# GpSimd's weight splits in a two-layer language-model tower, written in pieces of 512 columns

### Which function is being tuned?

```python
h = L0_tok_ref(x, Wq, Wk)                             # one-hot + positions, 4 attention layers
h = h + L0_attn_ref(layernorm(h), Wr, Wk, Wv, Wo, ...)   # RWKV, 16 heads of 128: scan over time
h = h + L0_ffn_ref(layernorm(h), w1, b1, w2, b2)         # ternary weights, 2048 wide, gelu
h = h + L1_attn_ref(layernorm(h), Wq, Wk, Wv, Wo)        # MoBA attention, 16 heads of 128
h = h + L1_ffn_ref(layernorm(h), lut, gate_idx, up_idx, down_idx)  # weights from a table of 16

# inside the two attention blocks, and for the products of every block
p = jax.nn.softmax(qk, axis=-1); o = jnp.einsum('bhst,bthd->bshd', p, v)
state = state * w + k * v; out = (state_before + u * k * v) * r
```

### What was edited?

Each of the two operations of a split is written as a loop over pieces of 512 columns (`CH`): four for a piece of 2048 columns, two for one of 1024. All rounding pieces come first, then the wait for the last of them, then the subtracting pieces. The semaphores are raised by the last piece of each loop, so what other engines see keeps its count and order.

```diff
         def split(pool, k, before, dst, nth, n=PW):
 
             wait_apart(pool, stg_full[k], 16 + before * 16)
-            ge.tensor_scalar(dst[0], stg[:, k, 0:n], 1.0, 0.0, ALU.mult, ALU.add).then_inc(pool_chain, 1)
+            for x in range(0, n, CH):
+                ins = ge.tensor_scalar(dst[0][:, x:x + CH], stg[:, k, x:x + CH], 1.0, 0.0, ALU.mult, ALU.add)
+            ins.then_inc(pool_chain, 1)
             pool.wait_ge(pool_chain, nth + 1)
-            ge.tensor_tensor(dst[1], stg[:, k, 0:n], dst[0], ALU.subtract).then_inc(w_ready, 1)
+            for x in range(0, n, CH):
+                ins = ge.tensor_tensor(dst[1][:, x:x + CH], stg[:, k, x:x + CH], dst[0][:, x:x + CH], ALU.subtract)
+            ins.then_inc(w_ready, 1)
```

### What does the profiler show before the change?

How to read it: one execution, slowest core, us unless ns; L and a number is a source line. 1 busy time by engine, 2 the same in 40 slices (tenths; PEclk the granted TensorE clock), 3 DMA queues, 4 the chain that set the end, 5 groups by cost and what they waited for, 6 DMA issues and landing times.

```text
span 2753.3 us, 35040 instructions
## 1 busy us (share of the span) xinstructions
PE 2423.6 (88%) x12786; PEld 1217.6 (44%) x12786; DVE 1825.1 (66%) x3279; ACT 778.3 (28%) x1695; POOL 512.6 (19%) x308
## 2 busy tenths in 40 slices
PE   4899349989999999689878999899899999889999
PEld 2555224434444444334334555455455455344444
DVE  7655887989999999856574444544544555677722
ACT  3555432111111111233313333333333333211111
POOL 4000122233323333213440000300300100300000
PEclk8999769999999999899989999999999999899999
DMA  2001000111111110101210000100100000100001
GB/s 98 31 30 44 33 15 31 35 49 48 31 36 48 49 33 32 42 37 46 76 46 16 1 1 1 62 1 2 62 1 1 16 31 1 50 1 1 1 1 61
DMA packets 25897, 82.91 MB, mean 30 GB/s; under 512 B 2944, under 2 KB 15488, under 8 KB 18688
## 3 DMA queue, kind: packets, MB, share of 16 engines
q1 hardware_dynamic: 25728, 80.67, 8.6%
HBM read 70.17 MB, written 10.49 MB: 29 GB/s over the span
## 4 chain that ended last, share of the span: by engine, by line
PE 54%; DVE 29%; issue 10%; ACT 4%; POOL 1%; DVEq 1%; DMA 0%; ACTq 0%; SPq 0%; POOLq 0%
PE ps L226 13%; PE ps L443 8%; PE ps L983 6%; DVE work L607 6%; PE ps L836 6%; PE ps L823 6%; DVE work L625 3%; PE ps L732 3%; PE ps L528 3%; DVE work L576 3%; DVE h L448 2%; PE ps L241 2%; PE ps L857 2%; PE ps L250 2%; DVE work L571 1%
## 5 line engine op out<-in xcount | busy, mean ns | idle before, releaser
L528 PE MATMUL ps<-planes,wa 128*128 128x512 f16 x2304 | 510.7, 381 | 24.3 <-DVE work L571 22.1
L528 PEld LDWEIGHTS ps<-planes,wa 128*128 128x128 f16 x2304 | 226.0, 98 | 299.8 <-issue 31.4
L443 PE MATMUL ps<-wa,work 128*128 128x512 f16 x1216 | 291.4, 394 | 55.8 <-POOL work L698 39.8
L226 PE MATMUL ps<-planes,wa 128*128 128x512 f16 x1152 | 271.6, 384 | 23.9 <-DVE planes L1442 16.3
L448 DVE TENSOR_TENSOR h<-ps,h 128x512 f32<-128x512 f32 x240 | 158.7, 685 | 92.7 <-PE ps L443 92.5
L443 PEld LDWEIGHTS ps<-wa,work 128*128 128x128 f16 x1216 | 120.4, 101 | 216.9 <-issue 67.4
L557 ACT ACTIVATE work<-work 128x512 f16<-128x512 f32 x64 | 40.3, 630 | 567.7 <-POOL work L696 567.7
L226 PE MATMUL ps<-planes 128*128 128x512 f16 x768 | 186.5, 387 | 4.5 <-issue 4.5
L607 DVE TENSOR_SCALAR work<-work,lutx,par 128x256 int32<-128x256 int32 x384 | 189.8, 563 | 0.0
L226 PEld LDWEIGHTS ps<-planes,wa 128*128 128x128 f16 (+1 forms) x1152 | 111.6, 99 | 152.4 <-DVE planes L1442 16.3
L696 POOL TENSOR_TENSOR work<-work 128x512 f32<-128x512 f32 x64 | 81.4, 1271 | 442.0 <-DVE work L582 442.0
(11 more groups left out here) (153 smaller groups left out, 4078.4 us busy)
## 6 DMA issues: line engine op xcount, KB each, us to landing
stg<-in_ff_w SPq DMA_DIRECT2D x16, 1024.0 KB, 4.8
stg<-in_rw_w SPq DMA_DIRECT2D x16, 1024.0 KB, 4.9
stg<-in_mo_w SPq DMA_DIRECT2D x16, 1024.0 KB, 4.8
work<-in_glu_idx SPq DMA_DIRECT2D x48, 128.0 KB, 2.1
glu_dec<-work SPq DMA_DIRECT2D x48, 128.0 KB, 1.7
stg<-glu_dec SPq DMA_DIRECT2D x6, 1024.0 KB, 4.8
out<-h SPq DMA_DIRECT2D x4, 1024.0 KB, 4.2
planes<-in_glu_idx SPq DMA_DIRECT2D x1, 2304.0 KB, 7.9
```

The lines of the kernel that those rows point to most:

```text
L226: mm = te.matmul(ps[:, bank, :], w(i, kt), x(j, kt), start=(kt == 0 and n == 0), stop=(kt == KT - 1 and n == 2))
L443: mm = te.matmul(ps[:, bank, :], x, y, start=(m == 0), stop=(m == len(pairs) - 1))
L528: mm = te.matmul(ps[:, 3 * m + what, :], rw_w(slot, what, i, kt, m), mix[what][j][:, kt, c * CH:c * CH + CH], start=(kt == 0 and z == 0), ...
```

### How long did it take before?

| | before |
|---|---|
| median of 3 runs | 2754.61 us (2750.97 to 2758.75) |
| profiled execution | 2755.32 us, span 2753.3 us |
| TensorE matmul busy | 2423.6 us (88%) |
| VectorE busy | 1825.1 us (66%) |
| ScalarE busy | 778.3 us (28%) |
| GpSimd busy | 512.6 us (19%), 308 instructions |
| chain that ended last | TensorE 54%, VectorE 29%, issue 10%, ScalarE 4%, GpSimd 1% |

### Faster or slower?

New time over old: 0.977, so faster.

| | before | after |
|---|---|---|
| median | 2754.22 us (2750.97 to 2758.75) | 2691.51 us (2687.97 to 2693.77) |
| ratio, 95% interval | | 0.977 (0.9752 to 0.9788) |
| span of the profiled execution | 2753.3 us | 2690.9 us |

A forecast was written before the change was run, and what follows sets the result against it. Where the change acts, the prediction took TensorE to wait for VectorE, held by GpSimd. MoBA 12, RWKV loop 9 and layernorms 5 us sum to 26 us off: 2728 us, range 2702 to 2752.

The forecast's parts named there:

- The mechanism: Wherever GpSimd splits weights: VectorE gets about one operation through at each boundary between two GpSimd operations, so shorter pieces shorten its waits.
- the price of the pieces: On GpSimd: four pieces for each half cost 0.9 us more per split, off the path except where GpSimd work queues behind.
- The strongest case against it: Four GpSimd operations without waits hold VectorE as one; some 25 splits each wait 0.9 us longer, about 2776 us; slower 0.10.
- the layernorms beside other splits: Layernorms running beside splits outside MoBA's later groups and the RWKV loop: 5 us off in all.
- MoBA's later groups: Three later MoBA weight groups: each 7.30 us wait falls about 5 us, next unit gives back about 1; 12 us off.
- The RWKV loop: Six of twelve splits meet scans: scans gain about 4 us, later waits take some back; 1.5 us net each, 9 us.

### Why was the prediction right in direction and too small?

The main cause of the 62.7 us: while GpSimd splits weights, VectorE's scalings, its scans and its operations with two SBUF operands are held until the GpSimd operation under way ends, and about one of them passes at each such end. Pieces of 512 columns shorten each hold: four scalings of a layernorm took 12.54 us before and 3.09 us after. TensorE, which waits for VectorE at these places, gets its inputs earlier: 0.97 us of waiting in a MoBA unit where it stood 7.30 us. VectorE's busy time, in which a held operation counts, fell by 54.5 us with the same instructions in it. Two partial changes show where the time went. Pieces beside the layernorms and at the end of the FFN alone took 29.8 us off, pieces beside the later MoBA units alone 22.5 us. If the two simply add, that is 52.3 of the 62.7 us. The other 10.4 us belong to splits that were not timed alone.

**The mechanism was right.** The prediction said that VectorE gets about one operation through at each boundary between GpSimd operations, and put the price of the pieces at 0.9 us for each split. Undisturbed, four rounding pieces take 2.37 us and four subtracting pieces 4.50 us, against 1.90 and 4.07 us whole: 0.9 us. The strongest case against it, that operations without a wait between them hold VectorE as one does, fell: four scalings of a layernorm take 3.09 us beside the pieces and took 12.54 us beside two whole splits. One sentence was too wide: that a VectorE operation on SBUF alone does not finish beside the second half of a split. In the kernel before, a reciprocal on SBUF alone took 0.18 us inside a whole subtraction:

```profile
1738.65 4.07 POOL L705 TENSOR_TENSOR planes<-stg,planes 128x2048 f16<-128x2048 f32 x1
...
1740.51 0.18 DVE L285 RECIPROCAL rinv<-rsum 128x4 f32<-128x4 f32 x1 [1.78 <-ACT work L279]
```

**The step that failed: the layernorms beside other splits, put at 5 us.** That term had no row behind it. With pieces in these splits alone (the four ahead of the RWKV loop and MoBA's first two weight groups) the kernel took 2724.9 us, 29.8 us off. In its profiled execution, the fastest of its runs, the gain was 13.4 us at the layernorm ahead of RWKV, 12.5 us at the start of MoBA, and 6.6 us at the end of the FFN, where two-operand subtractions and no layernorm are held. Two things make the layernorms dear. First, the four scalings of a chunk come one behind the other, each waits for a GpSimd operation of its own, and TensorE waits for them (3.06, 0.92 and 3.08 us at the chunk of 12.54 us). Second, several GpSimd splits stand back to back: at the start of MoBA the scalings of two chunks took 7.35 and 10.48 us before and 2.63 and 3.64 us after. The groups of waits of TensorE show it; before (engine, line, released by: total us, times, longest):

```profile
PE ps L408 <- DVE planes L399: 57.4, 9, 23.7
PE ps L250 <- DVE work L291: 41.8, 9, 12.9
...
PE ps L443 <- POOL work L698: 39.8, 16, 3.6
...
PE ps L528 <- DVE work L571: 22.1, 1, 22.1
```

and after:

```profile
PE ps L408 <- DVE planes L399: 41.6, 4, 22.5
PE ps L443 <- POOL work L698: 37.7, 17, 3.6
...
PE ps L528 <- DVE work L571: 28.6, 1, 28.6
...
PE ps L250 <- DVE work L291: 23.0, 12, 11.0
```

L408 is the transpose of a layernorm, L250 that of the softmax: 15.8 and 18.8 us less waiting. Not all of it was kept. L528 is the RWKV loop's first product, and its wait grew by 6.5 us: the first VectorE operation behind the layernorm came 20.6 us earlier, the loop only 14.1 us, since the operations between them now run beside the pieces of the last split and take 1.1 to 1.6 us each instead of 0.7. The size of the term could be read in the trace before: the 32 scalings of the first two layernorms had a mean of 1347 ns, two and a half times their median of 541 ns. Count, busy us and mean ns; then ns as least/median/most:

```profile
L399 DVE TENSOR_SCALAR planes<-h,mv,rstd 128x512 f32<-128x512 f32 x32 | 41.2, 1347 | 1.7 <-POOL rstd L390 1.7
```

```profile
L399 DVE TENSOR_SCALAR planes<-h,mv,rstd x32: 532/541/4274, 275.3 to 1182.3; 128x512 f32<-128x512 f32 x32
```

**MoBA's later groups: 4 us each forecast, about 7.5 us measured.** With pieces in these three groups alone (MoBA's last two weight groups and the last block's first) the kernel took 2732.2 us, 22.5 us off. The wait of 7.30 us fell to 0.97 us, more than the 5 us taken: of the four scalings only two waited for a whole subtracting piece (1.26 and 1.17 us), the others took 0.76 and 0.73 us, beside the rest of a piece and a rounding piece. The next unit gave back 0.5 to 1.3 us, about what was allowed for. TensorE's clock, which the forecast left out, adds to it. From 1750.80 to 1752.30 us, right behind the wait, the granted clock was 0.50 before (the level of 1.2 GHz, after TensorE had stood); after, it was 1.00 throughout (2.4 GHz). The six transposes there took 1.54 us before and 0.87 us after, the nine matmuls behind them 2.87 and 2.10 us: 1.4 us.

```profile
1752.13 2.87 PE L226 MATMUL ps<-planes,wa 128*128 128x512 f16 x9
```

```profile
1707.86 2.10 PE L226 MATMUL ps<-planes,wa 128*128 128x512 f16 x9
```

Before and after, over the 25 and 18 us around this wait:

```profile
1736.00:1761.00 25.00, 17.70 (x108) 10.08 (x106) 17.15 (x16) 4.92 (x14) 23.75 (x8) 0.86 0.36 126
```

```profile
1699.00:1717.00 18.00, 17.03 (x110) 9.45 (x109) 10.82 (x16) 5.83 (x18) 17.39 (x22) 1.00 0.31 102
```

The columns are length, busy time of TensorE, its weight load, VectorE, ScalarE and GpSimd, the clock, and the DMA's share and rate. The start of MoBA shows the same at its first projections. Before, the first two batches of 12 matmuls ran at or near the lower level (granted clock 0.53 and 0.57), with 5.82 us of waiting ahead of the second; after, only the first did (0.50, then 1.00):

```profile
1431.32 5.17 PE L823 MATMUL ps<-planes 128*128 128x512 f16 x12 [1.42 <-DVE planes L423]
...
1442.30 4.80 PE L823 MATMUL ps<-planes 128*128 128x512 f16 x12 [5.82 <-DVE planes L921]
```

```profile
1401.69 5.30 PE L827 MATMUL ps<-planes 128*128 128x512 f16 x12 [1.42 <-DVE planes L423]
...
1408.40 2.76 PE L827 MATMUL ps<-planes 128*128 128x512 f16 x12 [1.41 <-DVE planes L925]
```

**The RWKV loop: 9 us forecast, 4.9 us in the trace.** The scans gained what was taken, 6.31 to 1.64 us. But GpSimd's own product stands in the same queue behind the split, and the split, interrupted by VectorE, grew from 6.3 to 8.2 us. Before, that product waited 1.41 us for VectorE; now it waits for its own engine and starts 8.2 us after the split began instead of 7.7. What TensorE mostly waits for in this loop is GpSimd's second half of that product's split (L698 in the rows above), 39.8 us before and 37.7 us after. This stage was not timed alone, so its figure is the trace's, and it is uncertain by some us: in the traces of the two kernels whose loop was left whole the stretch came out the same and 3.7 us longer than before, and in those of the two others with pieces there 6.3 and 6.4 us shorter. The 1.9 us of the token attention is no clear gain either, since one kernel that left it whole showed 2.2 us there.

**Which VectorE operations are held.** A scaling from SBUF to SBUF took 4.15 us beside a whole subtracting operation and 0.29 us free; a subtraction that read PSUM took 0.67 us beside another such operation, and the reciprocal above 0.18 us. Three subtractions of two SBUF operands took 8.88 us beside the splits, and one takes 0.69 us free. The Trainium skill, page "SBUF — State Buffer", section "Who interferes with whom", says that a VectorE instruction in a two-port mode contends with GpSimd for a shared port pair: the first to issue has it for the whole instruction, and the other "fully blocks". One with two SBUF inputs contends with a GpSimd instruction that reads SBUF, and one with at most one SBUF input, outside the two-port modes, does not contend. The traces agree with that rule for the subtractions and the reciprocal; that the scalings, with one such input, run in a two-port mode is not shown by any row. By that rule pieces would shorten the hold, as they did.

**Still open.** How the gain divides between shorter waits and TensorE's clock was read at the one MoBA wait (6.3 and 1.4 us) and not for the whole kernel.

### What carries over to other kernels?

Where two engines hold one another for whole instructions, the length of the instruction off the critical path is a cost of the one that is on it. Before changing it, list every stage where that off-path work runs, and for each count the held operations that follow one another: here each took one end of an instruction of the other engine, so a row of four paid four times. Look also at what runs next beside the now longer off-path work: 6.5 us were given back ahead of the RWKV loop. A group whose mean lies far above its median (1347 against 541 ns here) can show where.

### What did the runs show of the hardware?

- Of the VectorE operations that are held, about one passes at each end of a GpSimd operation, also where GpSimd's operations follow without a wait: four scalings took 12.54 us beside two whole splits; in pieces of 1024 columns the first split alone held them 6.97 us; with the subtracting half in four, 6.01 us; in pieces of 512 columns, 3.09 us.
- Not every VectorE operation is held: a subtraction that read PSUM took 0.67 us, and a reciprocal on SBUF alone 0.18 us, inside whole subtracting operations of 4.07 us.
- The gain does not follow the count of boundaries: pieces of 1024 columns add a third of the boundaries and gave 31.8 of 62.7 us. At the layernorm chunk ahead of the RWKV loop the four scalings still meet both long subtracting pieces at 1024 columns, and none at 512.
- The pieces cost GpSimd 0.9 us for each split when undisturbed, but up to 4.1 us with VectorE passing between them: the split at 377.61 us took 4.10 + 6.14 = 10.2 us, against 6.2 us whole.
